# Width of the node windows in a four-model graph kernel: each group's own reach in place of 128 columns

## The chip, the cores and the metric

One Trainium2 chip, one of its cores. The time is device microseconds (us) of one launch of the whole program, the median of several runs. Most runs of one kernel agree within 0.3%.

## The reference

100,000 edges with a source and a destination among 6,250 nodes of 128 features; the edges are sorted by destination. Four graph models follow one another, each with a residual and a layer norm. What they share is a gather of a table's rows by `src` and a sum of them by `dst`:

```python
dst = minimum((6250 * uniform(100000) ** 2.0).astype(int32), 99999); src, dst = both in the order of argsort(dst)
# L0: edge_features = products of y[src], edge_attr and MLP(edge_attr_10); agg = segment_sum(edge_features, dst)
# L1: messages = (x[src] @ W_msg + b_msg) * sigmoid(x[src] @ Wa + x[dst] @ Wb + b); agg = segment_sum(messages, dst)
# L2: twice: the first 4 messages x[src] of each node, sorted per feature and weighed, batch norm
# L3: four times: mean = segment_sum(z[src], dst) / count; z = mean @ Wl.T + bl + z @ Wr.T, batch norm, relu
x = layernorm(x + L0(x)); x = layernorm(x + L1(x)); x = layernorm(x + L2(x)); x = layernorm(x + L3(x))
```

The square makes low nodes crowded: by the formula `expected_node` of the kernel, node number 6250 f² is reached after the share f of the edges, so the first edges share few nodes and the last ones many.

## The kernel before, in words

The edges are cut into 784 tiles of 128, four tiles to a group, 196 groups. A group's 512 edges reach a run of neighbouring nodes that begins at the group's base (the destination of its first edge, read from `bases` at run time). For each group a one-hot matrix is made on VectorE: for every edge and each of `WIN` = 128 places, 1 where `rel` (destination less base) equals the place. TensorE multiplies the gathered rows by the one-hots, tile by tile, into a window of 128 columns of PSUM (`sums`), and VectorE adds this window to 128 columns of the aggregate (`agg`, features by nodes) from the base on. A group holds fewer nodes than 128, the rest of the window is zeros.

The rows come by indirect DMA, one per tile, issued by GpSimd (POOL), into a ring of four groups (`RING`): before it issues group q, POOL waits until TensorE has summed group q - 4, the semaphore `summed`. Every pass has such a loop in all its engines:

- **The tensor pass** (`tensor_pass`, L0), all 196 groups, in float32. Per group VectorE makes the one-hots (L1246), then some one-hots of a counts matrix (`LateBuild`, L2495, L2501), then eight products (`TensorMath`, L1034 to L1046), then the two adds (L1239). TensorE does the hidden layer and weights of a later group (L1193, L1203), the products of the counts matrix (L2522), and the sums (L1224: 2 x 4 matmuls, which run as 16 instructions). ScalarE scales the rows (L1175) and runs the MLP's activation.
- **The gate pass** (`gate_pass`, L1), groups 111 to 195, 85 of them. The edges of the first 111 groups were turned into the dense counts matrix and go in as "dense steps" (weigh L1535, matmul L1449) between the groups. Beside each of the 85 groups, one or two of the first 111 are taken along for their slot tables alone, with windows of `HOT_WIN` = 64 (L1492, L1477, L1561). The group's own work: gates at the window's nodes (L1423), their sigmoid per tile (L1412), one-hots (L1495), one-hots times gates (L1541), sums (L1472), slot sums (L1480), adds (L1551, L1556).
- **The sort phases** (L2) have no windows.
- **The four sage passes** (`sage_pass`, L3, named pass30 to pass33), bfloat16 in three parts. Passes 31 and 32 are 256 features wide and take groups 111 to 195, passes 30 and 33 are 128 wide and take groups 138 to 195. Per group: one-hots (L1795), sums (L1771, 24 or 12 matmuls), scaling by 1/count (L1806) and add (L1813); beside them dense steps (L1747) with counts and table streamed by SP's queue, and the node's own term (L1731, L1826).

After each pass stands a **general pass** (`far_pass`) for edges whose destination lies outside the window. It is entered if `far.any` is set, and then goes through 48 windows and, but for the tensor pass, through the dense groups' missed edges; otherwise each engine reads the flag and jumps. `prep_phase` computes the flag on VectorE from the largest `rel` (it is set from 128 on) and from edges that the dense part misses. The order of all instructions is written out by hand in the program; no planner sets it. The lines that the change touches are those named above, `prep_phase` (L1944 to L2024) and `far_pass`.

Of the kernel before, what the change touches and what calls it, by code (L numbers as in the profile page):

```python
# [20 lines left out]
BF16 = mybir.dt.bfloat16  # L21
ALU = mybir.AluOpType
# [65 lines left out]

MOST_TILES = 16
# [27 lines left out]
HOT_WIN = 64  # L117
# [969 lines left out]
def tensor_pass(nc, gathers, name, table, width, idx, rel, iota, bases, aggs, extra):  # L1087

    A = 2
    with Scope(nc, name) as s:  # L1090
        rows = s.sb("rows", [P, RING, GROUP_TILES, width])
        hot = s.sb("hot", [P, 2, GROUP_TILES, WIN])
# [93 lines left out]
        def _(pe):  # L1186
# [24 lines left out]
            def body(i):  # L1211
                for h in range(RING):
# [18 lines left out]
        def _(dve):  # L1231
            def add_up(q, r, start):
# [4 lines left out]
                for a, region in enumerate(aggs):  # L1237
                    into = cols(region, start, WIN)
                    nc.vector.tensor_tensor(into, into, sums[:, r, a * WIN:(a + 1) * WIN], ALU.add).then_inc(added, 1)  # L1239

            def operands(i, h):
                q, r = i * RING + h, h % 2

                if holds_back(q - 1):
                    dve.wait_ge(summed, q - 1)
                nc.vector.tensor_tensor(hot[:, r, :, :], iota[:].unsqueeze(1).broadcast_to([P, GROUP_TILES, WIN]),  # L1246
                                        cols(rel, q * GROUP_TILES, GROUP_TILES).unsqueeze(2).broadcast_to([P, GROUP_TILES, WIN]),
# [39 lines left out]
def gate_pass(nc, gathers, name, table, idx, rel, iota_half, bases, dense, agg, extra):  # L1287
# [12 lines left out]
    with Scope(nc, name) as s:  # L1300
        rows = s.sb("rows", [P, RING, G, width])
        rel_half, hot_rel_half = s.sb("rel_half", [P, TILES - HOT_TILES], F16), extra["hot_rel"]
        hot, hot_narrow = s.sb("hot", [P, 2, G, WIN], BF16), s.sb("hot_narrow", [P, 2, 2, G, HOT_WIN], BF16)
        hot_sig = s.sb("hot_sig", [P, 2, G, WIN])
# [10 lines left out]
        slots_at, hot_slots_at, own_at = P, (2 * P, 2 * P + HOT_WIN), P  # L1315
# [55 lines left out]
        def _(act):  # L1371
# [26 lines left out]
            for j in range(COLD_GROUPS):  # L1398
# [11 lines left out]
                act.wait_ge(gathered[h], gathers.count(h, G * (j // RING) + tiles_of(HOT_GROUPS + j)))  # L1410
                for t in range(G):
                    ins = nc.scalar.activation(hot_sig[:, r, t, :], at_ps[:, 0:WIN], ACT.Sigmoid, bias=rows[:, h, t, P:P + 1])  # L1412
# [3 lines left out]
        def _(pe):  # L1416
            def at_dst(j, base):
# [5 lines left out]
                nc.tensor.matmul(at_ps[:, 0:WIN], extra["w_dst"], cols(x, base, WIN),  # L1423
# [31 lines left out]
            for j in range(COLD_GROUPS):  # L1455
# [14 lines left out]
                pe.wait_ge(operands_made, j + 1)  # L1470
                for t in range(G):
                    nc.tensor.matmul(sums[:, r, 0:WIN], rows[:, h, t, 0:P], hot_sig[:, r, t, :],  # L1472
                                     start=(t == 0), stop=(t == G - 1))
                for c, _ in enumerate(beside(j)):
                    at = hot_slots_at[c]
                    for t in range(G):
                        nc.tensor.matmul(sums[0:SLOT_ROWS, r, at:at + HOT_WIN], slot_in[:, r, 2 * c, t, :],  # L1477
# [1718 lines left out]
```

## Time and profile before

| | us |
|---|---|
| median of 3 runs | 4454.82 |
| lowest, highest | 4454.75, 4457.72 |
| the profiled execution, whole | 4441.66 |
| its span in the profile | 4439.8 |
| busy: TensorE matmul | 3271.5 (74%) |
| busy: TensorE weight loads | 2280.4 (51%) |
| busy: VectorE | 2620.9 (59%) |
| busy: ScalarE | 1293.9 (29%) |
| busy: GpSimd | 2927.1 (66%) |

The profile is of one execution, 13 us under the median. Busy time is the union of an engine's instructions. Two matmuls overlap in time, so a mean duration of a matmul is longer than the distance from one to the next; a stretch of n of them shows the distance. "Idle before, releaser" says what ended an engine's idle time; "issue" is time in which the engine waited for nothing that the profile shows.

### The profile page before, as it was taken

Reading aid. Unit: us, or ns where it says so; the run is one execution under the profiler, and the core shown is the slowest. Engines: PE = TensorE matmul, PEld = TensorE weight load, DVE = VectorE, ACT = ScalarE, POOL = GpSimd, SP = SyncE. Lnnn points to the kernel's source line nnn. Section 1 sums busy time; section 2 is a strip of 40 time slices with the busy share of each in tenths; the row PEclk is TensorE's granted clock in tenths of the full one; section 3 lists DMA queues with packets and bytes.
Section 4 is the critical chain, followed back from the end, with each engine's and each line's share of the span. In section 5 each row is a group of like instructions: output and inputs, shape, how many; then the busy total and the mean of one; then the engine's idle time right before and its main releaser. Section 6 shows DMA issues by size and latency. Waiting matters only on the chain. (4 is left out here: it accounts for less than half of the span.)

```text
span 4439.8 us, 67023 instructions
## 1 busy us (share of the span) xinstructions
PE 3271.5 (74%) x21947; PEld 2280.4 (51%) x22049; DVE 2620.9 (59%) x7485; ACT 1293.9 (29%) x2767; POOL 2927.1 (66%) x2851
## 2 busy tenths in 40 slices
PE   1677776777777777764544557997999789996986
PEld 1566665666555444432332234555666566664554
DVE  5788887878656777766766773335343443434233
ACT  1334343444424444434332340003110121112112
POOL 2777776776635777735747756764777577774775
PEclk7899998999898999975555568998999899998998
DMA  5224455568953444403443457774888578885875
GB/s 184 77 66 95 76 95 92 84 98 113 114 115 101 109 108 107 101 13 85 80 93 77 89 105 258 242 209 150 262 257 264 164 235 264 260 262 164 257 239 176
DMA packets 470428, 659.17 MB, mean 148 GB/s; under 512 B 108649, under 2 KB 335122, under 8 KB 469318
## 3 DMA queue, kind: packets, MB, share of 16 engines
q1 hardware_dynamic: 356294, 377.19, 33.9%
q0 software_dynamic: 113792, 277.69, 23.3%
q8 instruction: 182, 2.98, 0.3%
q14 instruction: 160, 1.31, 0.1%
HBM read 542.17 MB, written 112.46 MB: 147 GB/s over the span
## 5 line engine op out<-in xcount | busy, mean ns | idle before, releaser
L1688 POOL DMA_INDIRECT pass_rows<-table_sage,src_idx x1136 | 1104.7, 972 | 366.9 <-issue 340.8
L1145 POOL DMA_INDIRECT pass_rows<-table_tensor,src_idx x784 | 838.3, 1069 | 323.1 <-issue 227.9
L1747 PE MATMUL pass_dense_ps<-x 128*128 128x512 f16 x2352 | 539.6, 381 | 30.1 <-DMA x<-table_sage 30.0
L2608 POOL DMA_INDIRECT sort_rows<-table_sort,slot_idx x392 | 396.3, 1011 | 185.0 <-issue 117.6
L1366 POOL DMA_INDIRECT pass_rows<-table_gate,src_idx x338 | 370.2, 1095 | 172.8 <-issue 94.4
L1747 PE MATMUL pass_dense_ps<-rb 128*128 128x512 f16 x2058 | 423.5, 360 | 25.8 <-DMA rb<-table_sage 24.0
L1771 PE MATMUL pass_sums_ps<-pass_hot,pass_rows 128*128 128x128 bf16 x5472 | 354.3, 220 | 67.4 <-DMA pass_rows<-table_sage,src_idx 53.3
L1806 DVE TENSOR_TENSOR pass_scaled_sums<-pass_sums_ps,rc 128x128 f32<-128x128 f32 x340 | 83.4, 286 | 510.5 <-PE pass_sums_ps L1771 505.9
L1771 PEld LDWEIGHTS pass_sums_ps<-pass_hot,pass_rows 128*128 128x128 bf16 x5472 | 324.9, 98 | 105.6 <-issue 92.7
L1747 PEld LDWEIGHTS pass_dense_ps<-x 128*128 128x128 bf16 x2352 | 224.0, 98 | 272.3 <-DMA x<-table_sage 31.4
L1224 PE MATMUL pass_sums_ps<-pass_hot,pass_prod_a 128*128 128x128 f32 x1568 | 239.3, 301 | 141.1 <-DVE rd L1034 140.7
L1175 ACT ACTIVATE pass_y_ea<-pass_rows,rd 128x128 f32<-128x128 f32 x784 | 249.5, 393 | 283.4 <-DMA pass_rows<-table_tensor,src_idx 282.1
L2522 PE MATMUL pass_counts_ps<-rc 128*128 128x512 bf16 (+12 forms) x979 | 223.2, 343 | 146.9 <-ACT re L2555 100.5
L1224 PEld LDWEIGHTS pass_sums_ps<-pass_hot,pass_prod_a 128*128 128x128 f32 x1568 | 214.0, 209 | 186.2 <-issue 174.9
L1747 PEld LDWEIGHTS pass_dense_ps<-rb 128*128 128x128 bf16 x2058 | 190.1, 98 | 215.7 <-DMA rb<-table_sage 24.7
L1449 PE MATMUL pass_dense_ps<-pass_weighted,rd 128*128 128x512 f32 x392 | 213.3, 674 | 102.2 <-DVE pass_weighted L1535 102.1
L1806 DVE TENSOR_TENSOR rb<-pass_sums_ps,rc 128x128 f32<-128x128 f32 x116 | 33.8, 291 | 379.9 <-PE pass_sums_ps L1771 379.9
L1203 PE MATMUL pass_weight_ps<-fc,pass_hidden 100*128 100x128 f32 x1576 | 219.6, 284 | 19.9 <-ACT pass_hidden L1162 19.8
L1224 PE MATMUL pass_sums_ps<-pass_hot,rd 128*128 128x128 f32 x1568 | 226.9, 292 | 0.0
L2522 PEld LDWEIGHTS pass_counts_ps<-rc 128*128 128x128 bf16 x1064 | 96.9, 101 | 236.7 <-ACT re L2555 118.8
L1034 DVE TENSOR_TENSOR pass_prod_a<-pass_weight_ps,pass_y_ea 128x128 f32<-128x128 f32 (+1 forms) x392 | 164.2, 419 | 89.8 <-ACT pass_y_ea L1175 89.0
L2522 PE MATMUL sort_counts_ps<-sort_hot_key,sort_hot_low 128*128 128x512 bf16 (+3 forms) x308 | 133.3, 565 | 112.9 <-DVE sort_hot_key L2501 76.4
(374 smaller groups left out, 6518.6 us busy)
## 6 DMA issues: line engine op xcount, KB each, us to landing
rb<-dense SPq DMA_DIRECT2D x98, 512.0 KB
x<-dense SPq DMA_DIRECT2D x196, 256.0 KB
x<-table_sage SPq DMA_DIRECT2D x196, 192.0 KB
dense<-re SPq DMA_DIRECT2D x11, 3136.0 KB, 26.8
rb<-dense SPq DMA_DIRECT2D x98, 296.0 KB
pass_counts<-dense SPq DMA_DIRECT2D x98, 256.0 KB
rb<-table_sage SPq DMA_DIRECT2D x196, 96.0 KB
table_sage<-x SPq DMA_DIRECT2D x24, 768.0 KB
```

What stands on the lines that cost most here:

```text
L1034: return self.nc.vector.tensor_tensor(out, a, b, ALU.mult)
L1145: nc.gpsimd.indirect_dma_start(rows[:, h, t, :], None, table, bass.IndirectOffsetOnAxis(ap=idx[:, at:at + 1], axis=0)).then_inc(gathered[h ...
L1175: ins = nc.scalar.activation(y_ea0[:, r, t, :], rows[:, h, t, :], ACT.Copy, scale=cols(extra["edge_attr"], (q * GROUP_TILES + t) * 4, 1))
L1203: ins = nc.tensor.matmul(weight_ps[:, r, t * P:(t + 1) * P], hidden[:, r, t * P:(t + 1) * P], extra["w_fc2"], start=True, stop=True)
L1224: ins = nc.tensor.matmul(sums[:, r, a * WIN:(a + 1) * WIN], prod[:, r, t, :], hot[:, r, t, :], start=(t == 0), stop=(t == GROUP_TILES - 1))
L1366: nc.gpsimd.indirect_dma_start(rows[:, h, t, :], None, table, bass.IndirectOffsetOnAxis(ap=idx[:, at:at + 1], axis=0)).then_inc(gathered[h ...
L1449: ins = nc.tensor.matmul(dense_ps[:, at:to], messages[:, k, 0:P], weighted[:, n % 2, at:to], start=(b == 0), stop=(b == BLOCKS - 1))
L1688: nc.gpsimd.indirect_dma_start(rows[:, h, t, :], None, table, bass.IndirectOffsetOnAxis(ap=idx[:, at:at + 1], axis=0)).then_inc(gathered[h ...
L1747: ins = nc.tensor.matmul(dense_ps[:, a * most_cols + at:a * most_cols + to], table_ring[:, k, from_table:from_table + P], counts_ring[:, k ...
L1771: ins = nc.tensor.matmul(sums[:, r, a * P:(a + 1) * P], rows[:, h, t, at:at + P], hot[:, r, t, :], start=(t == 0 and part == 0), stop=(t = ...
L2522: ins = self.nc.tensor.matmul(self.counts[:, at:at + wide], self.hot_low[:, (t // G) % 2, t % G, :], self.hot_key[:, r, at:at + wide], sta ...
L2608: nc.gpsimd.indirect_dma_start(rows[:, b, j, :], None, table, bass.IndirectOffsetOnAxis(ap=slot_idx[:, at:at + 1], axis=0)).then_inc(gathe ...
```

## The change

Each group gets a reach, computed when the program is built: the nodes that it is expected to hold, plus five standard deviations and 3, rounded up to an even number, at most 128. The table for the 196 groups rises from 4 in steps of 2 about every fifth group: 4 at group 0, 26 at group 55, 48 at group 110, 48 to 82 in groups 111 to 195 (the last one, which the edges do not fill, has 28). Its mean is 43.1 over all groups, 26.4 over the first 111, 65.0 over the last 85 and 70.1 over the last 58. Then

- one-hots, sigmoids, one-hots times gates, sums, slot sums, scaling and adds of a group are as wide as its reach (in all passes, `HOT_WIN` too), with the same number of instructions in the same order;
- `prep_phase` subtracts each group's reach from `rel` and looks for values from 0 on; it gets three more VectorE instructions and one more load;
- `far_pass` goes over the windows and then over all groups: dense groups with `far.missed`, the others with the new `far.beyond` (edges past the reach but within 128). It has two semaphores for its gathers in place of one. It is entered as before only if `far.any` is set.

```diff
+def reach_of(group):
+    nodes = expected_node((group + 1) * GROUP_TILES) - expected_node(group * GROUP_TILES)
+    return min(WIN, 2 * math.ceil((nodes * (1 + 5 / math.sqrt(P * GROUP_TILES)) + 3) / 2))
...
-HOT_WIN = 64
+REACHES = [reach_of(group) for group in range(GROUPS)]
+MOST_REACH = max(REACHES)
+HOT_REACH = max(REACHES[:HOT_GROUPS])
...
 tensor_pass:
-ins = nc.tensor.matmul(sums[:, r, a * WIN:(a + 1) * WIN], prod[:, r, t, :], hot[:, r, t, :],
+ins = nc.tensor.matmul(sums[:, r, a * WIN:a * WIN + REACHES[q]], prod[:, r, t, :], hot[:, r, t, 0:REACHES[q]],
...
-nc.vector.tensor_tensor(into, into, sums[:, r, a * WIN:(a + 1) * WIN], ALU.add).then_inc(added, 1)
+nc.vector.tensor_tensor(into, into, sums[:, r, a * WIN:a * WIN + REACHES[q]], ALU.add).then_inc(added, 1)
...
-nc.vector.tensor_tensor(hot[:, r, :, :], iota[:].unsqueeze(1).broadcast_to([P, GROUP_TILES, WIN]),
+nc.vector.tensor_tensor(hot[:, r, :, 0:REACHES[q]], iota[:, 0:REACHES[q]].unsqueeze(1).broadcast_to(shape),
...
 gate_pass:
-ins = nc.scalar.activation(hot_sig[:, r, t, :], at_ps[:, 0:WIN], ACT.Sigmoid, bias=rows[:, h, t, P:P + 1])
+ins = nc.scalar.activation(hot_sig[:, r, t, 0:reach], at_ps[:, 0:reach], ACT.Sigmoid, bias=rows[:, h, t, P:P + 1])
...
-nc.vector.tensor_tensor(hot_sig[:, r, :, :], hot[:, r, :, :], hot_sig[:, r, :, :],
+nc.vector.tensor_tensor(hot_sig[:, r, :, 0:reach], hot[:, r, :, 0:reach], hot_sig[:, r, :, 0:reach],
...
 sage_pass:
-ins = nc.tensor.matmul(sums[:, r, a * P:(a + 1) * P], rows[:, h, t, at:at + P], hot[:, r, t, :],
+ins = nc.tensor.matmul(sums[:, r, a * P:a * P + reach], rows[:, h, t, at:at + P], hot[:, r, t, 0:reach],
...
 prep_phase:
+nc.vector.tensor_tensor(past_reach.rearrange("p (g t) -> p g t", t=GROUP_TILES),
+                        rel[:, 0:TILES].rearrange("p (g t) -> p g t", t=GROUP_TILES),
+                        reach_bc[:].unsqueeze(2).broadcast_to(shape), ALU.subtract)
+nc.vector.tensor_scalar(in_reach, rel[:, 0:TILES], WIN - 0.5, None, ALU.is_le)
...
-nc.vector.tensor_scalar(close, rel[:, 0:DENSE_TILES], HOT_WIN - 0.5, None, ALU.is_le)
-nc.vector.reduce_max(most_rel[:], rel[:, 0:TILES], mybir.AxisListType.X)
+nc.vector.tensor_scalar(close, past_reach[:, 0:DENSE_TILES], -0.5, None, ALU.is_le)
+nc.vector.scalar_tensor_tensor(far.beyond[:], past_reach, -0.5, in_reach, ALU.is_ge, ALU.mult)
+nc.vector.reduce_max(most_rel[:], past_reach, mybir.AxisListType.X)
...
-nc.vector.tensor_scalar(far.any[:], top[:], float(WIN), None, ALU.is_ge)
+nc.vector.tensor_scalar(far.any[:], top[:], -0.5, None, ALU.is_ge)
...
 far_pass:
-                if not tensor:
-                    with eng.Fori(0, hot_groups) as g:
-                        body(g + WINDOWS, g,
+                for first, end, mask in ((0, dense_groups, far.missed), (dense_groups, GROUPS, far.beyond)):
+                    if end > first:
+                        with eng.Fori(first, end) as g:
```

The order of the instructions stays; their widths change. On VectorE, one group of pass31 (`x` is the ring's room, `ra` and `rb` the two aggregates) reads before:

```order
L1795 TENSOR_TENSOR pass_hot<-sage_iota_half,x 128x512
L1806 ISA
L1806 TENSOR_TENSOR pass_scaled_sums<-pass_sums_ps,rc 128x128 x2
L1813 REGISTER_ALU
L1813 TENSOR_TENSOR ra<-ra,pass_scaled_sums 128x128
L1813 REGISTER_ALU
L1813 TENSOR_TENSOR rb<-rb,pass_scaled_sums 128x128
```

and the same group of the changed kernel:

```order
L1813 TENSOR_TENSOR pass_hot<-sage_iota_half,x 128x4x64
L1825 ISA
L1825 TENSOR_TENSOR pass_scaled_sums<-pass_sums_ps,rc 128x64 x2
L1832 REGISTER_ALU
L1832 TENSOR_TENSOR ra<-ra,pass_scaled_sums 128x64
L1832 REGISTER_ALU
L1832 TENSOR_TENSOR rb<-rb,pass_scaled_sums 128x64
```

Row for row it is the same work, half as wide here; nothing has moved.

## Rows read from the trace of the kernel before

**Rows 1.** Windows by stage: tensor, gate, sort, pass30, 31, 32, 33.
```profile
core 0: us, PE busy (x) PEld busy (x) DVE busy (x) ACT busy (x) POOL busy (x), PEclk, DMA share, GB/s
114.00:1292.00 1178.00, 862.61 (x6014) 711.70 (x6099) 926.63 (x2711) 490.23 (x1111) 838.26 (x784) 0.92 0.56 94
1380.00:1903.00 523.00, 401.58 (x2230) 246.12 (x2230) 383.02 (x1108) 230.34 (x540) 370.20 (x338) 0.94 0.42 105
2030.00:2680.00 650.00, 301.65 (x1108) 194.92 (x1124) 436.18 (x1273) 228.00 (x426) 431.73 (x427) 0.54 0.46 91
...
3083.00:3525.00 442.00, 418.91 (x3608) 277.63 (x3608) 170.30 (x532) 42.78 (x98) 328.20 (x338) 0.98 0.81 253
```

**Rows 2.** Costliest groups, the gathers: busy, mean ns; idle before, releaser.
```profile
L1688 POOL DMA_INDIRECT pass_rows<-table_sage,src_idx x1136 | 1104.7, 972 | 366.9 <-issue 340.8
L1145 POOL DMA_INDIRECT pass_rows<-table_tensor,src_idx x784 | 838.3, 1069 | 323.1 <-issue 227.9
...
L1366 POOL DMA_INDIRECT pass_rows<-table_gate,src_idx x338 | 370.2, 1095 | 172.8 <-issue 94.4
```

**Rows 3.** By line, tensor gathers: ns min/median/max; idle until (us, times).
```profile
L1145 POOL DMA_INDIRECT pass_rows<-table_tensor,src_idx x784: 938/947/2388, 114.3 to 1270.6; - x196
...
  PE pass_sums_ps L1224: 91.0, 36
```

**Rows 4.** By line, gate and sage gathers, the same columns.
```profile
  PE pass_sums_ps L1480: 39.1, 28
...
L1688 POOL DMA_INDIRECT pass_rows<-table_sage,src_idx x1136: 942/946/2500, 2682.7 to 4393.5; - x190
...
  PE pass_sums_ps L1771: 8.5, 28
```

**Rows 5.** Timeline of pass31: start us, duration us; gathers and a one-hot.
```profile
3186.99 0.95 POOL L1688 DMA_INDIRECT pass_rows<-table_sage,src_idx  x1 [0.30 <-issue]
...
3188.01 0.68 DVE L1795 TENSOR_TENSOR pass_hot<-sage_iota_half,x 128x512 bf16<-128x512 f16 x1
3188.24 1.27 POOL L1688 DMA_INDIRECT pass_rows<-table_sage,src_idx  x1 [0.30 <-issue]
```

**Rows 6.** VectorE in the tensor pass, by line: busy us, mean ns.
```profile
L2501 DVE TENSOR_SCALAR rc<-rc,rd 128x1176 bf16<-128x1176 f16 (+12 forms) x444 | 196.5, 477 | 20.7 <-PE pass_counts_ps L2522 20.7
...
L1246 DVE TENSOR_TENSOR pass_hot<-iota,rel 128x512 f32<-128x512 f32 x196 | 134.0, 684 | 5.3 <-issue 5.3
...
L1239 DVE TENSOR_TENSOR rb<-rb,pass_sums_ps 128x128 f32 x196 | 54.9, 280 | 0.0
```

**Rows 7.** VectorE in the gate pass, by line, the same columns.
```profile
L1541 DVE TENSOR_TENSOR pass_hot_sig<-pass_hot,pass_hot_sig 128x512 f32<-128x512 bf16 x83 | 57.5, 693 | 70.0 <-ACT pass_hot_sig L1412 69.3 <-issue 0.3
L1495 DVE TENSOR_TENSOR pass_hot<-iota_half,pass_rel_half 128x512 bf16<-128x512 f16 x83 | 55.9, 673 | 0.0
L1492 DVE TENSOR_TENSOR pass_hot_narrow<-iota_half,rd 128x256 bf16<-128x256 f16 x109 | 42.4, 406 | 0.1
```

**Rows 8.** Timeline, TensorE: sums of a group; gate pass (narrow windows), pass31.
```profile
1400.47 0.40 PE L1477 MATMUL pass_sums_ps<-pass_hot_narrow,rd 128*9 128x64 bf16 x8
...
3506.36 1.50 PE L1771 MATMUL pass_sums_ps<-pass_hot,pass_rows 128*128 128x128 bf16 x24
```

**Rows 9.** Timeline of the tensor pass: weight loads and matmuls of one half of the sums.
```profile
260.33 0.97 PEld L1224 LDWEIGHTS pass_sums_ps<-pass_hot,pass_prod_a 128*128 128x128 f32 x8 [1.41 <-issue]
260.36 1.13 PE L1224 MATMUL pass_sums_ps<-pass_hot,pass_prod_a 128*128 128x128 f32 x8 [1.13 <-DVE rd L1034]
```

**Rows 10.** Timeline of prep, TensorE: 49 columns against 128x128 float32 weights.
```profile
18.03 0.93 PEld L2031 LDWEIGHTS prep_count_ps<-prep_passed,prep_ones 128*128 128x128 f32 x4 [17.70 <-DVE ra L1962]
```

**Rows 11.** Timeline of prep, VectorE and TensorE: reductions, products, the wait for its end.
```profile
35.83 0.44 DVE L1996 TENSOR_SCALAR rb<-rel 128x552 f32<-128x552 f32 x1
36.19 0.96 DVE L1997 TENSOR_REDUCE prep_most_rel<-rel 128x1 f32<-128x784 f32 x1
...
44.30 0.37 PE L2035 MATMUL prep_most_ps<-ident,prep_most 128*1 128x128 f32 x1 [24.33 <-DVE prep_most L2013]
```

**Rows 12.** Timeline of the tensor pass: a gather after a long wait for sums.
```profile
680.71 0.94 POOL L1145 DMA_INDIRECT pass_rows<-table_tensor,src_idx  x1 [8.60 <-PE pass_sums_ps L1224]
```

More of the change, by code:

```diff
@@ L1422, in at_dst @@
                     pe.wait_ge(own_stored, owns_before(j))
-                nc.tensor.matmul(at_ps[:, 0:WIN], extra["w_dst"], cols(x, base, WIN),
+                reach = REACHES[HOT_GROUPS + j]
+                nc.tensor.matmul(at_ps[:, 0:reach], extra["w_dst"], cols(x, base, reach),
                                  start=True, stop=True).then_inc(at_made, 1)
@@ L1810, in add_up @@
                 for a in range(A):
-                    into = cols(aggs[a], start, WIN)
+                    into = cols(aggs[a], start, reach)
                     after_last_add(a)
-                    nc.vector.tensor_tensor(into, into, scaled_sums[:, a, :], ALU.add).then_inc(added, 1)
+                    nc.vector.tensor_tensor(into, into, scaled_sums[:, a, 0:reach], ALU.add).then_inc(added, 1)
                     last_add[a] = (added, j * A + a + 1)
@@ L1925, in _ @@
             sp.dma_start(hot_width, inputs["hot_width"].broadcast_to([P, DENSE_TILES])).then_inc(loaded, 16)
+            sp.dma_start(reach_bc[:], inputs["reach"].broadcast_to([P, GROUPS])).then_inc(loaded, 16)
             for load in loads:
@@ L1931, in _ @@
                 load.issue(sp)
-            sp.wait_ge(loaded, 192)
+            sp.wait_ge(loaded, 208)
         @block.vector
@@ L2046, in far_pass @@
     A = 1 if gate else 2 if tensor else width // P
-    T = GROUP_TILES
-    before = far.gathers
+    T, dense_groups = GROUP_TILES, 0 if tensor else hot_groups
+    turn = far.passes // 3
+    far_gathered, before = far.gathered[turn], far.gathers[turn]
     with Scope(nc, name) as s:
@@ L2127, in body @@
                     act.wait_ge(at_made, w)
-                    act.wait_ge(far.gathered, w * (16 * T) + before)
+                    act.wait_ge(far_gathered, w * (16 * T) + before)
                     for t in range(T):
@@ L2151, in body @@
                     pe.wait_ge(hot_made, w)
-                    pe.wait_ge(far.gathered, w * (16 * T) + before)
+                    pe.wait_ge(far_gathered, w * (16 * T) + before)
                 else:
@@ L2213, in body @@
                                    prod_a[:], prod_b[:])
-                    dve.wait_ge(far.gathered, w * (16 * T) + before)
+                    dve.wait_ge(far_gathered, w * (16 * T) + before)
                     m.y1_times_ea1()
@@ L2240, in _ @@
             windows(dve, body, start=True)
-    far.gathers += (WINDOWS - 1 + (0 if tensor else hot_groups)) * T * 16
+    far.passes += 1
+    far.gathers[turn] += (WINDOWS - 1 + GROUPS) * T * 16
 def tensor_post_phase(nc, X, aggs, lhs, attr_bc, loads):
```

95 lines of the change are left out of this document (56 added, 39 removed).

## The prediction

> **What bounds the kernel now.** I read the busy time by stage first. The passes that the change touches take 1178 us (tensor), 523 us (gate) and, for pass31, 442 us; pass32 is like it and passes 30 and 33 are shorter [rows 1]. In none of them is VectorE over 80% busy (926.63 of 1178 us in the tensor pass), while TensorE is busy for 418.91 of the 442 us of pass31. That row suggests that TensorE bounds the sage passes, so the next view is the one that can deny it: the gathers. A gather takes 946 ns (median) on POOL, and 0.30 us pass before the next one begins [rows 3 to 5]. 338 of them at 972 + 300 ns are 430 us, and pass31 lasts 442. In all four sage passes POOL waited 8.5 us for TensorE's sums [rows 4]; the rest of its idle time is its own issue (340.8 us) and 17.6 us at the starts [rows 2]. So **POOL bounds the sage passes**, and TensorE, though nearly full, keeps up with it. The tensor pass is the same with more slack lost: 784 gathers at 947 + 300 ns would be 978 us; they take 1069 ns in the mean, 96 us more, and POOL waited 91.0 us for sums in 36 places [rows 2, 3]. In the gate pass 338 gathers would be 421 us; the mean is 1095 ns, 50 us more, and 39.1 us are waits for sums [rows 2, 4]. The change can win only from these items: the lengthened gathers (96 + 50 + 30 us) and POOL's waits (91 + 39 + 8.5 us). The work it makes narrower lies elsewhere, on VectorE, TensorE and ScalarE.
>
> **What lengthens a gather.** In pass31 a gather beside nothing took 0.95 us. One that began 0.23 us after a one-hot (0.68 us) took 1.27 us, 0.32 more, and ended 0.82 us after the one-hot did, as far as a gather that must wait for the end of the one-hot early in its own work would [rows 5]. Going through the timeline of all 1136 gathers of the sage passes, I find 111 of this kind among the some 120 that ended over 50 ns late, so that is nearly all of the 30 us.
> The Trainium skill (SBUF — State Buffer, Who interferes with whom) says that a VectorE instruction with two SBUF inputs holds a port that GpSimd shares until it has finished, against a GpSimd instruction that reads SBUF; by that rule, the trace agrees for the one-hots, and the gain from shortening them is what I take below; the same page says descriptor making needs the write side and is left alone by such instructions, and by that reading the term would be 0.
>
> **Part by part.**
> - **Prep.** Three VectorE instructions of 784 elements and a load are added on the chain for which TensorE waits 24.33 us. Nearest rows: 784 elements in 0.96 us, 552 in 0.44 us for the one-input form (scaled to 784: 0.6) [rows 11]. 2 x 0.96 + 0.6 = 2.5, with the load's issue **+3 us**, between 0 (all hidden by later loads) and +5.
> - **VectorE.** An add of 128 takes 280 ns, a one-hot of 512 takes 684 ns [rows 6]: 1.05 ns an element on 145 ns fixed. At the mean reach of 43.1 the tensor pass's one-hot falls to 327 ns and the two adds by 90 ns each: 0.54 us a group, 105 us over 196 groups. In the gate pass one-hots (673 ns) and products (693 ns) fall to about 420 ns at 65 places, the narrow ones (406 ns) to 255 ns at 26.4 [rows 7]; with the adds 0.9 us a group, 78 us. VectorE does not bound, so none of this counts by itself. It counts where it frees POOL, next.
> - **Lengthened gathers.** Where a gather runs into a one-hot, the time lost is what is left of it, so for random phase it goes with the square of the duration. Sage: 684 to about 425 ns leaves 0.39 of it, and if instead only the end moves up, each of the 111 loses up to 0.26 us of a mean 0.23. I take **-20 us** of 30 (ends -8 and -28). Gate: the one-hots open a chain of short instructions and each chain gets 0.4 us shorter; **-20 us** of 50 (ends 0 and -35). Tensor: the one-hot is one of six SBUF-only instructions in a group, beside L2501 (477 ns, 444 of them) which stay [rows 6]; **-20 us** of 96 (ends 0 and -45).
> - **POOL's waits for sums.** Half of the 91 us of the tensor pass lies in eight waits of 4 to 10 us, like that of 8.60 us [rows 12], where stores of the dense matrix or loads hold up the gathers' landing and the ring of four runs dry; a faster VectorE does not shorten the landing, only the catching up. The other waits are VectorE being late. **-25 us** (ends 0 and -70). Gate: **-15 us** of 39 (ends 0 and -35). Sage: **-6 us**, of the 8.5 and the last group's tail, where 24 matmuls and four VectorE instructions are narrow.
> - **TensorE.** 24 sums in pass31 stand 57 ns apart ((1.50 - 0.22) / 23), the narrow ones of the gate pass 30 ns [rows 8]; at 65 columns the 5472 sums of the sage passes could save some 27 ns each, 140 us of work. Its cover is POOL, so I cost it at nothing; it would be the main term if TensorE bounded. In float32 nothing is saved at all: 8 sums take 1.13 us with 0.97 us of weight loads under them [rows 9], and with 49 columns four loads still took 0.93 us at the lower clock [rows 10], so the loads set the distance and stay 128 wide.
> - **TensorE's clock.** In the tensor and gate passes it was granted 0.92 and 0.94 of 2.4 GHz, in the sort phases, where TensorE is 46% busy, 0.54, that is mostly 1.2 GHz [rows 1]. The float32 sums will stream a third to a half of the columns, and some stretches of low clock will be added: **+10 us** in the tensor pass, +0 elsewhere (ends 0 and the third rival).
> - **General pass.** Not entered, as before: by the reference's own inputs (seed 0) every group's nodes end at least 3 places inside its reach. Its code is longer, its jump is not.
>
> Sum: +3 - 20 - 20 - 20 - 25 - 15 - 6 + 10 = **-93 us**; I take -88, since waits and lengthened gathers partly cover the same time. The profiled execution would fall from 4441.66 to 4354 us, the median, 13 us above it, from 4454.8 to **4367 us** (-2.0%).
>
> **Rivals.**
> 1. *The gathers are bound by something that stays.* The waits are the DMA landings, and a gather that escapes the one-hot runs into the next instruction. For it: L2501 and the products stay, the eight long waits. Against it: in the sage passes the one-hot is alone. Then only 28 us go there and a few in the gate pass: about -25 us, 4430 us.
> 2. *Everything but POOL's own issue goes.* All waits and all lengthening vanish: -(96 + 50 + 30 + 91 + 39 + 8.5) + 3, 4143 us. Against it: the long waits at landings. A half of that, 4300 us, is the low end.
> 3. *The clock falls in the tensor pass* (slower). Its group has 24 float32 weight loads, at 0.97 / 8 = 0.12 us each 2.9 us, at the lower level 0.93 / 4 = 0.23 us, 5.6 us [rows 9, 10]; with L1193 and about 1.0 us of count products doubled too, TensorE needs some 4.3 us a group at 2.4 GHz and 8.2 us at 1.2 GHz, against 6.0 us (1178 / 196) now. If half of the groups ran at the lower level, 98 x 2.2 = +215 us would stand against -88: about 4580 us. It decides from about 40 groups, a fifth of the pass, on. Before the change about 16% of the pass had the lower clock, in short pieces. For it: the early groups, whose reach is under 30 and whose count products are small. Against it: the loads, half of TensorE's work there, stay as dense as they are.
> The Trainium skill (TensorE: Matmul & The Clock Gate, What's actually happening) says that the throttled level is the default and that a busy engine is what releases it; by that rule a pass with less matmul work can fall back, which is this rival; the trace agrees in that the sort phases sit at the lower level, and no row shows a pass with full loads and short matmuls.
> 4. *The general pass is entered* (the change does not do what it says): then 6 passes x over 240 groups x 4 gathers x 1.25 us, over 7 ms more. The inputs speak against it.
>
> **How the numbers follow.** Forecast 0.66; rival 1 0.15; rival 2 0.05; rival 3 0.13; rival 4 0.01. A difference of 0.2%, 9 us, is about what a measurement of this kernel can tell from none. Forecast, rivals 1 and 2 are faster, but for 0.05 in which the terms come out at their near ends; so faster 0.81, same 0.05, slower 0.14. The forecast's own ends are 4300 (contention and waits at their far ends, in part) and 4435; rival 1 lies within, and I stretch the range to 4455 to hold a mild form of rival 3 that eats the gain: 4300 to 4455.
>
> **What would show it.** Right: the mean of L1688's gathers falls from 972 to near 955 ns, L1366's from 1095 to near 1035, L1145's from 1069 to near 1045; POOL's waits for sums fall to about 65, 24 and 4 us; VectorE's one-hots take 330, 420 and 430 ns in the mean; float32 weight loads as far apart as before; sage's bfloat16 sums closer together, with TensorE idle for gathers instead; granted clock of the tensor pass at 0.85 or more. Wrong: unchanged gather means (rival 1), a granted clock under 0.75 in the tensor pass with TensorE above 85% busy (rival 3), a pass31 shorter than its gathers' 338 x 1.25 = 422 us.

## The result and the profile after

| | before | after |
|---|---|---|
| median, runs | 4454.78 us, 10 | 4524.79 us, 9 |
| lowest, highest | 4443.26, 4458.67 | 4486.36, 4556.68 |
| profiled execution, whole | 4441.66 | 4500.56 |
| its span | 4439.8 | 4498.7 |
| granted TensorE clock, mean | 0.868 | 0.800 |

The change makes the kernel slower: ratio 1.0156, 95% interval 1.0125 to 1.0187. I had predicted 4367 us, 2.0% faster, with a range of 4300 to 4455 us. The after kernel is also less even from run to run: its nine runs lie 70 us apart (65 without the highest), the ten of before 15.

Windows by stage of the kernel after (tensor, gate, pass31), cut at the first and last gather of each pass; the columns are those of [rows 1]:

```profile
117.00:1397.00 1280.00, 1096.76 (x5941) 908.29 (x6027) 836.73 (x2686) 480.43 (x1101) 791.70 (x784) 0.71 0.50 83
1506.00:1974.00 468.00, 386.59 (x2146) 239.60 (x2145) 296.90 (x1069) 208.52 (x526) 330.81 (x338) 0.89 0.46 117
3158.00:3585.00 427.00, 370.76 (x3530) 221.61 (x3531) 122.47 (x515) 43.01 (x98) 321.42 (x339) 0.97 0.84 264
```

The tensor pass carries the loss. TensorE has narrower matmuls than before and is busy for 1097 us in place of 863, at a granted clock of 0.71 in place of 0.92 [rows 1].

The gathers on the page of the kernel after (busy, mean ns, idle before, releaser), to be read beside [rows 2]:

```profile
L1704 POOL DMA_INDIRECT pass_rows<-table_sage,src_idx x1136 | 1089.6, 959 | 366.6 <-issue 339.1
L1153 POOL DMA_INDIRECT pass_rows<-table_tensor,src_idx x784 | 791.7, 1010 | 491.4 <-PE pass_sums_ps L1232 289.7
L1375 POOL DMA_INDIRECT pass_rows<-table_gate,src_idx x338 | 330.8, 979 | 176.3 <-issue 94.8
```

A gather got shorter in every pass. But in the tensor pass POOL now waits 289.7 us for sums, where it waited 91.0 us [rows 3].

Who waits for whom in the tensor pass of the kernel after (us in total, times, longest):

```profile
ACT re L2588 <- PE pass_counts_ps L2555: 392.8, 83, 8.3
POOL pass_rows L1153 <- PE pass_sums_ps L1232: 289.7, 140, 10.1
POOL pass_rows L1153 <- issue: 197.5, 643, 0.6
DVE rc L2534 <- PE pass_counts_ps L2555: 186.0, 150, 5.5
ACT pass_hidden L1170 <- PE pass_hidden_ps L1201: 184.6, 73, 5.6
```

POOL, ScalarE and VectorE all wait for TensorE: the pass has changed its bound. The same view of before began with the gathered rows; ScalarE waited there 200.0 us for the counts (`re`) in place of 392.8, and VectorE 20.7 us [rows 6] in place of 186.0:

```profile
ACT pass_y_ea L1175 <- DMA pass_rows<-table_tensor,src_idx: 272.8, 86, 17.7
```

The clock rows of the page, before and then after, each digit a fortieth of its own span:

```profile
PEclk7899998999898999975555568998999899998998
```

```profile
PEclk8565677878767888986555557999999989998998
```

The clock is lowest in the first quarter of the tensor pass, in the groups with the smallest reach. The four quarters of the kernel after:

```profile
117.00:440.00 323.00, 296.32 (x1438) 261.98 (x1454) 201.40 (x705) 106.25 (x274) 208.12 (x212) 0.58 0.23 62
440.00:763.00 323.00, 283.89 (x1548) 233.72 (x1574) 214.85 (x704) 116.77 (x281) 205.25 (x203) 0.71 0.51 85
763.00:1086.00 323.00, 260.68 (x1627) 208.46 (x1652) 226.79 (x707) 132.71 (x295) 210.98 (x204) 0.85 0.55 89
1086.00:1397.00 311.00, 255.86 (x1332) 204.12 (x1350) 193.68 (x574) 124.69 (x251) 167.36 (x166) 0.70 0.71 96
```

In the first row TensorE is busy for 92% of the time at a clock of 0.58. The same stretch of before, with 128 columns in each sum, has it busy for 73% at 0.91:

```profile
117.00:440.00 323.00, 236.96 (x1688) 205.78 (x1707) 264.35 (x808) 128.81 (x318) 249.30 (x238) 0.91 0.33 78
```

So the busy share does not tell the clock here; at the lower clock the same loads take up to 1.9 times as long, which raises the share by itself. The last quarter has the widest reaches (64 to 82, but for the very last group) and yet only 0.70, so the width of the sums is not all that sets the clock either.

The Trainium skill (TensorE: Matmul & The Clock Gate, What's actually happening) calls the throttled state the default, which a busy engine releases; by that rule, read with the busy share of the profile (92% against 73%), the first quarter should have the higher clock after the change, and the trace does not agree (0.58 against 0.91); read with the work that was taken away, it does.

What a lower clock costs stands in the timeline: eight float32 weight loads and their matmuls of 18 to 20 columns, in a stretch of high clock and in one of low clock of the kernel after.

```profile
332.14 0.97 PEld L1232 LDWEIGHTS pass_sums_ps<-pass_hot,pass_prod_a 128*128 128x128 f32 x8 [1.25 <-DVE ra L1247]
332.18 1.04 PE L1232 MATMUL pass_sums_ps<-pass_hot,pass_prod_a 128*128 128x18 f32 x8 [0.96 <-DVE ra L1247]
...
366.81 1.83 PEld L1232 LDWEIGHTS pass_sums_ps<-pass_hot,pass_prod_a 128*128 128x128 f32 x8 [0.27 <-issue]
366.96 1.80 PE L1232 MATMUL pass_sums_ps<-pass_hot,pass_prod_a 128*128 128x20 f32 x8
```

0.97 us is what eight loads took with 128 columns under them too [rows 9]. So my reading that the loads set the distance in float32 holds: at the higher level the narrow sums save nothing, and at the lower one the loads take 1.83 us. Of the 392 sets of eight such loads in the tensor pass, 49 (12.5%) took over 1.5 us before and 172 (44%) after.

Where the 58.9 us between the two profiled executions lie, pass by pass from the first gather to the end of the last:

| | before | after | difference |
|---|---|---|---|
| up to the first gather | 114.3 | 117.5 | +3.2 |
| tensor pass | 1157.2 | 1278.8 | +121.6 |
| gate pass | 503.7 | 467.8 | -35.9 |
| the four sage passes | 1449.7 | 1434.5 | -15.2 |
| all between and behind the passes | 1214.9 | 1200.1 | -14.8 |

### The profile page after: what moved, and what is told of

Same layout as the page of the kernel before. It is cut to its first block and busy times, and to the rows that moved or that the text cites. A ratio compares the mean times of both kernels' runs of the same rounds, so it can differ in the third digit from the quotient of the medians.

```text
span 4498.7 us, 67027 instructions
## 1 busy us (share of the span) xinstructions
PE 3404.9 (76%) x21947; PEld 2358.6 (52%) x22049; DVE 2339.1 (52%) x7488; ACT 1268.7 (28%) x2767; POOL 2824.9 (63%) x2851
## 5 line engine op out<-in xcount | busy, mean ns | idle before, releaser
L1153 POOL DMA_INDIRECT pass_rows<-table_tensor,src_idx x784 | 791.7, 1010 | 491.4 <-PE pass_sums_ps L1232 289.7
L2555 PE MATMUL pass_counts_ps<-rc 128*128 128x512 bf16 (+12 forms) x979 | 287.0, 420 | 137.7 <-ACT re L2588 89.7
L1825 DVE TENSOR_TENSOR pass_scaled_sums<-pass_sums_ps,rc 128x54 f32<-128x54 f32 (+18 forms) x340 | 60.9, 221 | 575.3 <-PE pass_sums_ps L1788 524.8
L1788 PE MATMUL pass_sums_ps<-pass_hot,pass_rows 128*128 128x68 bf16 (+18 forms) x5472 | 215.7, 193 | 156.0 <-DMA pass_rows<-table_sage,src_idx 145.3
L1211 PE MATMUL pass_weight_ps<-fc,pass_hidden 100*128 100x128 f32 x1576 | 315.8, 364 | 18.3 <-ACT pass_hidden L1170 18.0
L2534 DVE TENSOR_SCALAR rc<-rc,rd 128x1176 bf16<-128x1176 f16 (+12 forms) x444 | 210.3, 488 | 187.4 <-PE pass_counts_ps L2555 186.0
L1232 PEld LDWEIGHTS pass_sums_ps<-pass_hot,pass_prod_a 128*128 128x128 f32 x1568 | 271.5, 255 | 66.3 <-issue 32.2
L1788 PEld LDWEIGHTS pass_sums_ps<-pass_hot,pass_rows 128*128 128x128 bf16 x5472 | 195.9, 97 | 206.8 <-issue 197.9
L1211 PEld LDWEIGHTS pass_weight_ps<-fc,pass_hidden 100*128 100x128 f32 x1576 | 279.0, 265 | 21.7 <-issue 21.3
L1232 PE MATMUL pass_sums_ps<-pass_hot,pass_prod_a 128*128 128x6 f32 (+39 forms) x1568 | 269.2, 322 | 22.7 <-DVE ra L1247 21.6
L1232 PE MATMUL pass_sums_ps<-pass_hot,rd 128*128 128x6 f32 (+39 forms) x1568 | 282.9, 332 | 0.0
L1232 PEld LDWEIGHTS pass_sums_ps<-pass_hot,rd 128*128 128x128 f32 x1568 | 268.0, 257 | 0.0
## 6 DMA issues: line engine op xcount, KB each, us to landing
rb<-dense SPq DMA_DIRECT2D x98, 296.0 KB
```

Of the source, the lines that this page charges most:

```text
L1153: nc.gpsimd.indirect_dma_start(rows[:, h, t, :], None, table, bass.IndirectOffsetOnAxis(ap=idx[:, at:at + 1], axis=0)).then_inc(gathered[h ...
L1211: ins = nc.tensor.matmul(weight_ps[:, r, t * P:(t + 1) * P], hidden[:, r, t * P:(t + 1) * P], extra["w_fc2"], start=True, stop=True)
L1232: ins = nc.tensor.matmul(sums[:, r, a * WIN:a * WIN + REACHES[q]], prod[:, r, t, :], hot[:, r, t, 0:REACHES[q]], start=(t == 0), stop=(t = ...
L1788: ins = nc.tensor.matmul(sums[:, r, a * P:a * P + reach], rows[:, h, t, at:at + P], hot[:, r, t, 0:reach], start=(t == 0 and part == 0), s ...
L2534: self.nc.vector.tensor_scalar(self.hot_key[:, r, 0:keys], self.iota[:, 0:keys], self.key[:, late:late + 1], None, ALU.is_equal).then_inc( ...
L2555: ins = self.nc.tensor.matmul(self.counts[:, at:at + wide], self.hot_low[:, (t // G) % 2, t % G, :], self.hot_key[:, r, at:at + wide], sta ...
```

## The experiments

The theory (C): the narrow float32 sums of the tensor pass let TensorE's clock fall, the loads then take up to twice as long, and TensorE, which kept up before, bounds the pass. Rivals: VectorE's shorter work or a new order of hand-overs (V), the prep or something shared (P), or simply too much TensorE work (W).

### Wide streams, narrow rest

```diff
+def streamed(q):
+    return WIN
...
-        hot = s.sb("hot", [P, 2, GROUP_TILES, MOST_REACH])
+        hot = s.sb("hot", [P, 2, GROUP_TILES, WIN])
...
-ins = nc.tensor.matmul(sums[:, r, a * WIN:a * WIN + REACHES[q]], prod[:, r, t, :], hot[:, r, t, 0:REACHES[q]],
+ins = nc.tensor.matmul(sums[:, r, a * WIN:a * WIN + streamed(q)], prod[:, r, t, :], hot[:, r, t, 0:streamed(q)],
...
+            nc.vector.memset(hot[:], 0.0).then_inc(blank_made, 1)
+            dve.wait_ge(blank_made, 1)
```

The columns past the reach multiply zeros or an earlier group's one-hots, and nobody reads their sums.

> Theory C (clock): the narrow sums of the tensor pass let TensorE's clock fall there (granted 0.72 after, 0.92 before), and its float32 weight loads then take 255 instead of 192 ns. With the sums streaming 128 columns again, and one-hots and adds left narrow, the clock of the tensor pass is back above 0.88, the loads are back near 192 ns, its gathers span at most the 1157 us of the kernel before (1279 after) and rather 1110 for the narrower VectorE work, and the whole takes 4350 to 4400 us, less than either kernel. Theory V (VectorE's narrow work or the new order of hand-overs is what delays the sums): nothing comes back, the gathers still span about 1280 us, the clock stays near 0.72, the whole 4500 us or more.

Measured: 4361.79 us, ratio 0.9792 (0.9766 to 0.9817). The gathers of the tensor pass span 1147.3 us. The same kernel was run again beside a later one: 4359.96 us, 0.9781 (0.9767 to 0.9795), gathers over 1134.9 us. Windows and gathers of that second run, the gathers by line:

```profile
117.00:440.00 323.00, 235.69 (x1723) 203.13 (x1744) 234.64 (x831) 131.53 (x326) 247.48 (x245) 0.93 0.33 80
...
117.00:1250.00 1133.00, 845.45 (x5928) 696.44 (x6014) 823.54 (x2678) 483.96 (x1098) 798.97 (x783) 0.92 0.55 93
```

```profile
L1159 POOL DMA_INDIRECT pass_rows<-table_tensor,src_idx x783 | 799.6, 1021 | 338.4 <-issue 223.8 <-PE pass_sums_ps L1238 110.2 <-POOLq L228 4.4
```

Three times the columns, and TensorE is busy for 236 us in place of 296 in the first quarter. Theory C holds for the clock, the whole and the bound of 1157 us on the gathers; V falls. Two of its figures missed: the gathers came to 1147.3 and 1134.9 us, not to 1110, and the load went from 255 ns back to 210 in the mean, which is what it was before (209); the expected 192 is the median, in all three kernels. The wait for sums went from 289.7 to 110.2 us. The 128 wide sums had been work that held the clock up.

### The tensor pass wholly as before

The changed kernel with `REACHES[q]` replaced by `WIN` at all places of `tensor_pass` (one-hots, sums, adds).

> The tensor pass is wholly 128 wide, the gate and sage passes stay narrow. Both theories: the gathers of the tensor pass span 1157 us again at a clock of 0.92, the gate pass keeps its 36 us and the sage passes their 15 us, so the whole takes about 4390 us (4380 to 4410). A third theory, P (the loss comes from the longer prep or from something the passes share), would leave it above 4440. Against the first run of this batch it gives what the narrow VectorE work of the tensor pass is worth by itself: C expects 0 to 45 us.

Measured: 4379.02 us, 0.983 (0.9805 to 0.9856), gathers of the tensor pass over 1157.6 us, of the gate pass over 472.3 us, 1 us under the lowest whole that was expected. P falls. With the first run this gives what VectorE's narrower work is worth in the tensor pass when the clock is left alone: 17 us by the medians, 10 to 23 us by the spans of the pass (1157.6 against 1147.3 and 1134.9).

### One-hots wide, sums narrow

```diff
-                shape = [P, GROUP_TILES, REACHES[q]]
-                nc.vector.tensor_tensor(hot[:, r, :, 0:REACHES[q]], iota[:, 0:REACHES[q]].unsqueeze(1).broadcast_to(shape),
+                shape = [P, GROUP_TILES, WIN]
+                nc.vector.tensor_tensor(hot[:, r, :, :], iota[:].unsqueeze(1).broadcast_to(shape),
```

> Only the tensor pass's one-hots are 128 wide again, its sums and adds stay narrow. Theory C: TensorE does what it does in the changed kernel, so its clock stays near 0.72, the gathers span 1280 us or a little more, the whole takes 4500 to 4560 us. Theory V: the one-hots' new time is what shifts the hand-overs, the gathers go back to about 1160 us and the whole to about 4390 us.

Measured: 4529.98 us, 1.0182 (1.0137 to 1.0226); gathers over 1295.0 us, granted clock 0.70 from 117 to 1250 us. V falls a second time: the width of the one-hots doesn't decide, that of TensorE's sums does. The one-hots' buffer has its old layout here too, so that is no cause either.

### Idle matmuls in place of wide sums

```diff
+                    for k in range(IDLE):
+                        ins = nc.tensor.matmul(sums[:, r, 2 * WIN:4 * WIN], prod_a[:, r, 0, :],
+                                               prod_a[:, r, 2 * (k % 2):2 * (k % 2) + 2, :].rearrange("p t f -> p (t f)"),
+                                               start=True, stop=True)
```

> The changed kernel with two more float32 matmuls of 256 columns a group of the tensor pass, whose results nobody reads. Theory C: streaming keeps the clock up, so the clock is back above 0.88 and the pass gets shorter although TensorE does more: gathers in 1110 to 1180 us, the whole 4360 to 4420 us. Rival W (TensorE simply has too much work a group, whatever the clock): some 0.8 us of streaming more in each of 196 groups on an engine that is already the bound, so 1400 us and more for the gathers and 4620 us or more for the whole.

Measured: 4470.81 us, 1.0035 (1.001 to 1.0059). Windows over the whole pass, and the added matmuls up to 1250 us, by line:

```profile
116.00:1352.00 1236.00, 1071.29 (x6796) 896.23 (x6797) 834.81 (x2683) 482.91 (x1101) 801.39 (x784) 0.89 0.52 86
```

```profile
L1238 PE MATMUL pass_sums_ps<-pass_prod_a 128*128 128x256 f32 x712 | 228.6, 450 | 0.0
```

C expected clock and time, and only the clock came back in full: 0.89, with 47 slow sets of eight loads in 392 as in the kernel before (49). The gathers span 1235.0 us, 44 less than in the changed kernel although TensorE had more to do, which W excludes, but 55 more than C's upper end. TensorE is busy for 87% of the pass, and POOL still waits 222.2 us for it. I had not counted under C that these columns take time of their own (228.6 us up to 1250 us, about 1.3 us a group), while those of the sums lie under weight loads that are there anyway. That is why the wide sums are the cheap way.

### Half of the gate's and sage's change, twice

Both start from the kernel before, with its tensor pass and prep, so without the change's general pass; they hold for inputs whose groups stay within the reach. Adds, scaling and sigmoids are as wide as the reach in both. In the first the sums are too, and one-hots and products stay 128 (64) wide; in the second it is the other way round. The main lines of each, as they differ from the changed kernel:

```diff
-reach = REACHES[HOT_GROUPS + j]
+reach = WIN
 nc.vector.tensor_tensor(hot_sig[:, r, :, 0:reach], hot[:, r, :, 0:reach], hot_sig[:, r, :, 0:reach],
```

```diff
-sums[:, r, a * P:a * P + reach], rows[:, h, t, at:at + P], hot[:, r, t, 0:reach],
+sums[:, r, a * P:a * P + WIN], rows[:, h, t, at:at + P], hot[:, r, t, :],
```

> The kernel before (prep and tensor pass untouched) with TensorE's part of the change in the gate and sage passes: sums, sigmoids and adds as wide as the reach, but VectorE's one-hots and products 128 (64) wide as before. Theory K (VectorE's instructions with two SBUF inputs lengthen the gathers, and what the change wins there is their shortening): the gate gathers stay near 1094 ns in the mean and span about 500 us, the sage gathers stay near 972 ns and span 295, 430, 428 and 295 us, the whole 4435 to 4455 us. Theory L (the gain comes from shorter sums, which free the ring earlier): 977 ns or waits gone, gate near 470 us, the whole near 4400 us.

> The other half: the kernel before with one-hots, products, sigmoids and adds of the gate and sage passes as wide as the reach, but every sum streaming 128 (64) columns. Theory K: the gate gathers fall to about 980 ns and span about 470 us, the sage passes win their 15 us, the whole 4390 to 4410 us. Theory L: nearly nothing, 4440 us or more. Should the clock matter in the gate pass too (0.94 before, 0.88 after), this kernel's gate pass is up to 10 us shorter than the 468 us of the changed kernel.

Measured: VectorE wide 4430.76 us, 0.9942 (0.9923 to 0.9961); streams wide 4382.64 us, 0.9846 (0.9812 to 0.9879). The gathers on the two pages, VectorE wide first:

```profile
L1709 POOL DMA_INDIRECT pass_rows<-table_sage,src_idx x1136 | 1112.3, 979 | 366.8 <-issue 345.7
...
L1376 POOL DMA_INDIRECT pass_rows<-table_gate,src_idx x338 | 363.7, 1076 | 162.3 <-issue 97.5
```

```profile
L1712 POOL DMA_INDIRECT pass_rows<-table_sage,src_idx x1136 | 1089.5, 959 | 367.7 <-issue 335.9
...
L1376 POOL DMA_INDIRECT pass_rows<-table_gate,src_idx x338 | 333.5, 987 | 165.3 <-issue 96.7
```

VectorE's width sets the gathers' length: 1095 ns before and 1076 with VectorE wide, 987 and 979 with it narrow. In the sage passes it is 972 and 979 against 959 and 959. K holds for the gathers. For the gate pass as a whole L has a part: its gathers span 503.7 us before, 486.8 with one-hots and products wide and the rest narrow, 459.2 with only the streams wide, and 467.8 with everything narrow. Beside narrow VectorE work, narrow streams cost some 9 us: the nine kernels here with the changed kernel's gate pass span 465.4 to 472.3 us, and 459.2 lies below all of them. Beside wide VectorE work, narrow streams, adds and sigmoids together won 17, by one execution; no run tells these three apart. Both kernels came out a little under the least that K gave, 4431 against 4435 us and 4383 against 4390: the 17 us are what K leaves out in the first. The windows say what goes with the 9 us: from first to last gather, TensorE was granted 0.95 with streams wide, 0.89 in the changed kernel. That the clock is not the whole account shows in the first of the two, which at 0.91 took 17 us less than the kernel before at 0.94.

```profile
1375.30:1834.40 459.10, 378.83 (x2156) 233.76 (x2154) 299.46 (x1076) 208.56 (x526) 333.40 (x338) 0.95 0.47 120
```

```profile
1506.00:1973.80 467.80, 386.39 (x2146) 239.60 (x2145) 296.79 (x1068) 208.52 (x526) 330.81 (x338) 0.89 0.46 117
```

In the sage passes the streams are worth nothing: the four gather spans add up to 1435.3 us with streams wide, 1434.5 in the changed kernel, and 1457.2 with VectorE wide (1449.7 before). That bears out that POOL bounds them and TensorE's halved work there counts for nothing.

### Wide streams in the first half, and two widths between

The function of the first experiment, in the changed kernel, with

```diff
-    return WIN
+    return WIN if q < GROUPS // 2 else REACHES[q]
...
-    return WIN
+    return max(64, REACHES[q])
...
-    return WIN
+    return max(96, REACHES[q])
```

> The changed kernel with the tensor pass's sums streaming 128 columns in the first half of its groups only (there the reach is smallest). Theory C (clock): the lower clock of the changed kernel lay mostly in the early groups (0.58 in the first 323 us of the pass, 0.71 and 0.85 in the next two), so at least two thirds of the 130 us come back: clock near 0.9 in the first half, 0.75 to 0.9 in the second, gathers spanning 1150 to 1200 us, the whole 4365 to 4430 us. If the clock instead depended on the pass as a whole, half would come back: 4430 us or more.

> The changed kernel with the tensor pass's sums streaming 64 columns (the reach where that is more). A dose between the reach (6 to some 90, 43 in the mean) and 128. Theory C: the clock lies between the two, nearer to 128's, since groups with a reach of 64 held a clock above 0.8: 0.80 to 0.92, gathers 1140 to 1210 us, the whole 4360 to 4440 us. If what counts is that every column is streamed that before was, hardly anything comes back: 4480 us.

> The changed kernel with the tensor pass's sums streaming 96 columns. Streams of the reach (43 in the mean), 64 (66 in the mean) and 128 columns gave clocks of 0.72, 0.81 and 0.92 in the tensor pass and gathers of 1279, 1209 and 1147 us. Theory C: a dose between, 0.87 to 0.92 and 1150 to 1180 us, the whole 4370 to 4400 us. A jump between 64 and 96 (all of it back: 1147 us, 4362 us) or between 96 and 128 (nothing more than at 64: 4439 us) would each say that the clock follows a step and not the dose.

Measured, in order: 4412.88 us, 0.9907 (0.9874 to 0.9941); 4438.76 us, 0.9969 (0.9942 to 0.9995); 4357.55 us, 0.9774 (0.9758 to 0.979). First and third quarters of the tensor pass, in the same three kernels:

```profile
117.00:440.00 323.00, 239.61 (x1748) 205.60 (x1749) 235.89 (x837) 131.28 (x325) 246.25 (x246) 0.92 0.33 80
...
763.00:1086.00 323.00, 269.33 (x1583) 211.27 (x1583) 225.04 (x681) 131.84 (x288) 200.39 (x197) 0.81 0.66 95
```

```profile
117.00:440.00 323.00, 274.94 (x1619) 238.67 (x1620) 221.24 (x782) 120.74 (x303) 233.93 (x234) 0.73 0.32 77
...
763.00:1086.00 323.00, 260.13 (x1636) 203.55 (x1637) 229.50 (x703) 134.42 (x292) 209.33 (x204) 0.86 0.69 100
```

```profile
117.00:440.00 323.00, 244.13 (x1723) 211.91 (x1744) 234.49 (x832) 131.30 (x326) 246.05 (x245) 0.90 0.33 80
...
763.00:1086.00 323.00, 251.66 (x1649) 202.60 (x1675) 234.51 (x709) 136.53 (x295) 211.43 (x204) 0.90 0.62 94
```

All in one table, the tensor pass of the kernels in which VectorE's work is narrow (clock from 117 to 1250 us; the share is that of the 392 sets of eight float32 loads of the sums that took over 1.5 us):

| columns a sum streams | clock | slow load sets | gathers span, us | POOL's waits for sums, us |
|---|---|---|---|---|
| the reach, 43 in the mean (after) | 0.72 | 44% | 1278.8 | 289.7 |
| the reach, and two idle matmuls a group | 0.89 | 12% | 1235.0 | 222.2 |
| at least 64, 66 in the mean | 0.81 | 28% | 1208.8 | 199.5 |
| 128 in the first half, then the reach | 0.86 | 23% | 1189.8 | 177.2 |
| 96 | 0.91 | 12% | 1145.0 | 122.3 |
| 128, two runs | 0.92 | 13%, 12% | 1147.3, 1134.9 | 123.3, 110.2 |

Where no work is added that takes time of its own, time and clock go together, in steps of 43, 66 and 96 columns; between 96 and 128 nothing is left to gain. That last point is a half-miss: I expected a dose up to 128, and 4370 to 4400 us for 96.

The same pass by quarters of its 196 groups, from first gather to first gather (us, granted clock):

| groups, reach | after | at least 64 | 128 in the first half | 128, second run |
|---|---|---|---|---|
| first 49, 4 to 24 | 296.0, 0.59 | 271.5, 0.71 | 257.0, 0.92 | 258.1, 0.93 |
| next 49, 24 to 44 | 311.8, 0.68 | 288.9, 0.84 | 272.6, 0.92 | 272.2, 0.92 |
| next 49, 44 to 62 | 314.5, 0.84 | 302.8, 0.87 | 310.6, 0.82 | 294.2, 0.94 |
| last 49, 64 to 82 (the very last 28) | 356.6, 0.73 | 345.9, 0.78 | 349.6, 0.76 | 310.4, 0.91 |

The loss stays with the groups that are narrow: with wide streams only in the first half, that half gets all of its time and clock back, and the second keeps most of its loss. But narrow is not the whole measure. The last quarter, the widest, loses 46 us against the second run of 128, more than any other, and the kernel that streams 64 columns in the first and in the third quarter alike is granted 0.71 in one and 0.87 in the other. What else differs between the quarters was not tested.

### A version that beats both

The first experiment's kernel, with the gate pass's sums at 108 columns, its narrow ones at 56 (what the memory has room for), everything of VectorE and ScalarE as wide as the reach:

```diff
+GATE_WIDE, HOT_WIN = 108, 56
...
-                reach = REACHES[HOT_GROUPS + j]
+                reach = GATE_WIDE
                 for t in range(G):
                     nc.tensor.matmul(sums[:, r, 0:reach], rows[:, h, t, 0:P], hot_sig[:, r, t, 0:reach],
```

> The first run's kernel with the gate pass's sums streaming wide as well: 108 columns (56 for the narrow slots), which is what its tiles have room for, while everything of VectorE and ScalarE stays as wide as the reach. Theory C (clock): the gate pass is granted 0.92 or more instead of 0.88, its POOL waits for sums fall from 45 to about 30 us, its gathers span about 460 us instead of 469, and the whole takes 4345 to 4360 us, 5 to 12 us less than the first run's kernel. If the 10 us between the two gate passes had another reason (two runs of one kernel differ by as much), no difference: 4362 us.

> The first run's kernel again, on the same chip and in the same rounds as the one with the gate pass's streams wide, so that the two can be compared: 4355 to 4370 us, the gate pass's gathers 467 to 472 us.

Measured beside each other on one chip: 4348.32 us, 0.9752 (0.9737 to 0.9767), against 4359.96 us, 0.9781 (0.9767 to 0.9795). The gate pass has its clock back:

```profile
1368.50:1828.50 460.00, 377.59 (x2148) 231.60 (x2147) 298.22 (x1072) 208.22 (x526) 331.74 (x338) 0.94 0.47 119
```

Its gathers span 460.0 us against 465.4 and 469.2 in the first experiment's two runs, and POOL waits 31.6 us against 40.6 and 44.9. The 12 us between the medians fit this, but the two intervals touch, and 5 us were lost in the other direction between the tensor passes (1139.5 against 1134.9). Against the nine executions of the changed kernel's gate pass, 465.4 to 472.3 us, this one gains 5 to 12 us. How much of that reaches the whole is not settled. The first experiment's kernel came out at its expected time, its gate pass 2 us under the 467 expected. Beside before, and beside the change, the kernel is faster beyond doubt: by 2.5%, and, by medians of different batches, about 176 us.

## Why the prediction was wrong

- **TensorE's clock, "+10 us in the tensor pass": the step that failed.** It was mis-sized by more than ten times. Streaming the reach in place of 128 columns is worth 1278.8 less 1141.1 us (mean of the two wide runs), +138 us: the lower clock made TensorE the bound of the pass. The mechanism was my third rival. Its own price comes out near this: 122 more of the 392 load sets at the lower level are 61 groups, and 61 by 2.2 us are 135 us, an estimate. That is past the 40 groups from which, by its working, it decides. I gave it 0.13. "Against it: the loads, half of TensorE's work there, stay as dense as they are" was the wrong weight: dense loads did not hold the clock. The rival also placed the loss in the early groups; the last quarter lost as much.
- **TensorE's streams, 0: right.** In float32, loads take 0.97 us for eight at 18 columns as at 128. Since they save nothing, there was only a clock to lose there. In bfloat16 the narrow streams saved work and no time, as forecast; the distance that I gave as 57 ns comes to 56 by its own working.
- **POOL's waits for sums.** Tensor, -25: wrong, +199 us, and still +19 to +32 us where the clock is held. My reading of the latter, which no run takes apart: before, POOL lost time in longer gathers, and when these are shorter it comes to the same sums earlier and waits. Gate, -15: wrong, +3. Sage, -6: the waits fell by about 3 us.
- **Lengthened gathers.** Tensor, -20: 38 us shorter with wide streams, 47 in the change; of the 38 about 16 reach the span of the pass, where this term and that of the waits promised 45. Gate, -20: 39 us, past the far end of 35 that I gave, and the whole of what the pass won (-36). That my two gate terms add up to -35 is luck, since the one is half of what was measured and the other did not happen. Sage, -20: 15 us. The Trainium skill (SBUF — State Buffer, Who interferes with whom) lets a VectorE instruction with two SBUF inputs hold back only a GpSimd instruction that reads SBUF; by that rule, the gate runs agree if a gather counts as reading (1076 ns with wide one-hots and products, 979 with narrow ones, narrow streams in both), and they speak against its remark that descriptor making is left alone.
- **Prep, +3:** +3.2 us up to the first gather, 1.7 to 2.9 in the other kernels with the new prep. **General pass, 0:** not entered.
- **Between the passes:** -14.8 us, of which I had counted a part in sage's -6. Each stretch from the last gather of one sage pass to what follows is 1.5 to 6.2 us shorter, where sums and adds of the last groups are narrow; no run took this apart.
- **The sum.** Without the clock's term I had -98 us, 4357. With the clock held, the two runs of the first experiment took 4361.79 and 4359.96 us. This agreement is luck in part: the tensor pass won 10 and 22 us where my terms gave 45, the four sage passes 13 and 18 where they gave 26, the gate pass 35 and 38 where they gave 35, and 15 and 11 us came from between the passes, for which I had no term but sage's tail.
- **The sign to look for** was named: a clock under 0.75 in the tensor pass with TensorE over 85% busy. It was 0.71 and 86%.

## What to carry over

Before a matmul is made narrower, ask two things of the trace: does the distance between matmuls follow the columns at all (bfloat16 sums did, float32 ones stayed at their weight loads), and what does the engine stream then in that stretch, since its clock can fall and take the loads and every other matmul with it. Narrow the other engines' work, and leave TensorE's columns wide where they lie under loads anyway. In a stretch where TensorE is 70% busy, write down what it does at half the clock before counting any gain.

## What the runs showed of the hardware

- A granted clock of 0.58 with TensorE 92% busy (loads 81% busy), and of 0.93 with it 73% busy and the same number of loads a group. The engine's busy share and its clock went opposite ways, in part because a lower clock lengthens the busy time.
- More work on an engine made its pass shorter: three times the streamed columns of the sums, 138 us less.
- In bfloat16 the distance follows the columns. 24 sums of pass31 took 1.50 us at 128 columns [rows 8]; timeline of the kernel after:

```profile
3187.11 0.68 PEld L1788 LDWEIGHTS pass_sums_ps<-pass_hot,pass_rows 128*128 128x128 bf16 x24 [1.22 <-issue]
3187.14 0.76 PE L1788 MATMUL pass_sums_ps<-pass_hot,pass_rows 128*128 128x50 bf16 x24 [0.75 <-DMA pass_rows<-table_sage,src_idx]
```

- The changed kernel varies more from run to run: 70 us in nine, against 6 us in five of the first experiment's second set. That a clock between the two levels is the reason is not shown: the kernel with idle matmuls, at 0.89, lies 42 us apart in ten runs, that with wide streams in the first half, at 0.86, 8 us in four.
- Left open: what the float32 loads do to the clock by themselves, since no run changed the loads without the columns, and why the last quarter of the tensor pass, at 64 to 82 columns, has a lower clock (0.73) than the third (0.84).
